# Token stage: a 972-row contraction in 8 chunks of 122 rows, with the patches on ScalarE's DMA queue

**Trace summary.** How to read it: one execution, slowest core, us unless ns; L and a number is a source line. 1 busy time by engine, 2 the same in 40 slices (tenths; PEclk the granted TensorE clock), 3 DMA queues, 4 the chain that set the end, 5 groups by cost and what they waited for, 6 DMA issues and landing times.

```text
span 419.7 us, 6838 instructions
## 1 busy us (share of the span) xinstructions
PE 360.9 (86%) x2510; PEld 316.8 (75%) x2510; DVE 247.4 (59%) x427; ACT 187.0 (45%) x424; POOL 223.8 (53%) x159
## 2 busy tenths in 40 slices
PE   2688496598999999999529999999999999999960
PEld 2588343497898989897417789898898989899960
DVE  3596674873999999997697455533433335321210
ACT  5691046937568668750001443333433334333410
POOL 3693505195866676684103086475756565455340
PEclk9979598556999999999655999999999999999995
DMA  7880002111235343439952299999999999993223
GB/s 232 274 301 9 1 2 72 43 50 64 113 114 168 115 169 114 169 118 379 403 214 64 65 289 299 271 276 296 302 305 293 272 296 278 304 295 58 22 30 52
DMA packets 20198, 75.45 MB, mean 180 GB/s; under 512 B 2965, under 2 KB 10450, under 8 KB 15210
## 3 DMA queue, kind: packets, MB, share of 16 engines
q1 hardware_dynamic: 12978, 67.25, 45.2%
q0 software_dynamic: 7184, 7.72, 11.5%
HBM read 69.67 MB, written 5.74 MB: 180 GB/s over the span
## 4 chain that ended last, share of the span: by engine, by line
PE 79%; DVE 10%; DMA 3%; issue 2%; ACT 2%; POOL 1%; POOLq 1%; SPq 1%; DVEq 0%; ACTq 0%
PE PS L440 73%; DMA work<-in_w_sh 3%; PE PS L714 2%; PE PS L552 1%; PE PS L485 1%; PE PS L715 1%; DVE PS L1179 1%; DVE st L1222 1%; DVE work L1257 1%; DVE work L1418 1%; DVE PS L1312 1%; ACT work L929 0%; DVE h L1241 0%; ACT work L886 0%; DVE h L1340 0%
## 5 line engine op out<-in xcount | busy, mean ns | idle before, releaser
L960 ACT ACTIVATE work<-PS,par 128x128 f32<-128x128 f32 x222 | 61.2, 375 | 116.1 <-PE PS L440 116.1
L440 PE MATMUL PS<-ring,work 72*128 72x144 f32 (+3 forms) x672 | 105.3, 313 | 1.1 <-ACT work L929 1.1
L440 PEld LDWEIGHTS PS<-ring,work 72*128 72x128 f32 (+1 forms) x672 | 99.5, 202 | 6.0 <-issue 1.7
L440 PE MATMUL PS<-work 128*128 128x128 f32 (+4 forms) x732 | 101.4, 310 | 1.2 <-ACT work L929 1.2
L440 PEld LDWEIGHTS PS<-work 128*128 128x128 f32 (+2 forms) x732 | 92.6, 189 | 6.4 <-issue 2.9
L337 POOL TENSOR_TENSOR work<-work 128x1152 f32<-128x1152 f32 x23 | 62.4, 2711 | 28.2 <-DVE work L1318 23.7
L1099 POOL DMA_INDIRECT work<-xn,idx x37 | 43.0, 1161 | 55.8 <-DVE idx L1469 24.6
L1312 DVE TENSOR_TENSOR_SCAN PS<-work,PS 128x1152 f32<-128x1152 f32 x24 | 61.4, 2560 | 10.2 <-PE PS L440 8.8
L1500 DVE COPY work<-PS 128x256 f32<-128x256 f32 x37 | 15.7, 425 | 71.7 <-PE PS L715 71.7
L440 PE MATMUL PS<-work,ring 128*128 128x128 f32 (+1 forms) x480 | 49.6, 289 | 0.6 <-DVE work L1500 0.4
L440 PEld LDWEIGHTS PS<-work,ring 128*128 128x128 f32 (+1 forms) x480 | 46.0, 196 | 3.6 <-issue 0.9
(11 more groups left out here) (165 smaller groups left out, 315.4 us busy)
## 6 DMA issues: line engine op xcount, KB each, us to landing
ring<-in_wx SPq DMA_DIRECT2D x20, 1152.0 KB, 7.7
work<-in_wx SPq DMA_DIRECT2D x17, 1152.0 KB, 7.9
work<-bc SPq DMA_DIRECT2D x24, 576.0 KB, 3.8
work<-in_w_sh SPq DMA_DIRECT2D x2, 1215.0 KB
work<-in_x_t SPq DMA_DIRECT2D x2, 729.0 KB
work<-in_w_sh SPq DMA_DIRECT2D x1, 810.0 KB
win_s<-in_w_in SPq DMA_DIRECT2D x1, 768.0 KB
work<-xn,idx POOLq DMA_INDIRECT x37, 5.4
```

The source lines that it names most:

```text
L440: return pe.matmul(o, a, b, start=start, stop=stop, **k)
L960: act.activation(hT[:, k, m], PS[:, 2 * b + m % 2, (m // 2) * CAP:(m // 2 + 1) * CAP], ACT.Gelu, bias=bias).then_inc(done, 1)
```

**Timings so far.**

- time, median of 3 runs (lowest, highest): 424.32 us (420.13, 424.52)
- profiled execution: time, span: 421.54 us, 419.7 us
- TensorE clock, mean over the span: 0.897 of full speed
- from the start to the last token product: 38.05 us
- share of the span busy: PE, DVE, ACT, POOL: 86%, 59%, 45%, 53%

**Computes.**

```python
x5 = jnp.concatenate([x] + _shifts(x), axis=-1)
tokens = _patchify(x5, PATCH)                       # (16, 36, 3840)
mu = jnp.mean(tokens, axis=-1, keepdims=True)
var = jnp.mean(jnp.square(tokens - mu), axis=-1, keepdims=True)
ln = (tokens - mu) * jax.lax.rsqrt(var + EPS) * gamma + beta
h = jnp.einsum('bnf,fd->bnd', ln, W) + b            # W: 3840 x 192
```

**Change tried.**

```diff
-KC, NKC = 2 * WIN * CH, WIN // 2
+WINDOW = WIN * WIN * CH
+KC, NKC = 122, 8
 LOADS = ((0, 1), (1, 3), (3, 6), (6, NKC))
...
             for g, (lo, hi) in enumerate(LOADS):
                 sp.dma_start(wsh_s[:, lo:hi], w_sh[:, lo:hi]).then_inc(ld_w[g], 16)
-                sp.dma_start(x_s[:, lo:hi], x_t[:, lo:hi]).then_inc(ld_x[g], 16)
...
         @block.scalar
         def _(act):
 
+            for g, (lo, hi) in enumerate(LOADS):
+                act.dma_start(x_s[:, lo:hi], x_t[:, lo:hi]).then_inc(ld_x[g], 16)
             act.wait_ge(ld_gb, 16)
...
-    p = p.transpose(2, 4, 5, 0, 1, 3).reshape(NKC, KC, N).transpose(1, 0, 2)
+    p = np.pad(p.transpose(2, 4, 5, 0, 1, 3).reshape(WINDOW, N), ((0, NKC * KC - WINDOW), (0, 0)))
+    p = p.reshape(NKC, KC, N).transpose(1, 0, 2)
...
-        o = o.reshape(NSH, NKC, KC, -1)
+        o = np.pad(o.reshape(NSH, WINDOW, -1), ((0, 0), (0, NKC * KC - WINDOW), (0, 0))).reshape(NSH, NKC, KC, -1)
```

**Outcome.** The kernel now needs 22.4% more time.

| | before | after |
|---|---|---|
| median (lowest to highest), 4 runs each | 423.81 us (420.13 to 424.52) | 518.06 us (517.83 to 519.02) |
| profiled execution: time, span | 421.54 us, 419.7 us | 517.95 us, 516.0 us |

After to before 1.2244, 95% interval 1.218 to 1.2308: the kernel is 94 us slower. GpSimd's step to the token's inverse standard deviation, which follows the last token product, starts at 134.27 us in place of 40.27 us, so 94.0 us are lost before it, and 2.3 of the 96.3 us between the spans behind it, less than the spread of the runs of before.

What follows compares the result with a forecast made beforehand. It took the third weight group's landing, VectorE's folds, then unbroken TensorE work to the last token product as the bound; 2.4 us removed and 2.3 us added meant no change, 424.2 us, range 420.5 to 427.5.

Steps and rivals of the forecast that it cites:

- The step that failed: Before the third weight group's fold: 1233 KB more to land first, at 273 to 308 GB/s some 4.3 us.
- not 2.3: VectorE's start on the third weight group: about 2.3 us later, from 4.3 us more loading and about 2 us back.
- no wait at all: Last weight group and patches: not waited for, as TensorE runs without a pause to the last token product.
- the ways named for the time to end otherwise: At the weight loads: queues sharing by bytes give 428.1 us; two queues keeping the old landing time give 421.9 us.
- How the two queues share: Patches beside the weights: if queues share by rows, 1647 KB of patches move beside three weight groups of 2745 KB.
- the other case: Queues share by bytes: all 2196 KB of patches pass before the third weight group, 6.2 us later, kernel 428.1 us.
- TensorE's saving of 2.4 us: Last weight group: two chunks in place of three, a third of 6.05 us products and 1.14 us column sums goes.
- That 122 rows cost a product nothing: TensorE's token products: contraction of 122 rows should add no time, as the free size stays.
- The 2 us that two queues were to give back: Weight and patch loads: issue on two queues fills engines sooner, only 0.84 busy before; about 2 us, an estimate.
- ScalarE's issues: Kernel start: ScalarE's four load issues are hidden, since its first weights come at 4.9 us.

**Why the prediction was wrong.**

**The main cause.** A load of 122 rows is served by two of the 16 DMA engines. The changed kernel's weights and patches moved at 53 GB/s with a DMA busy share of 0.13, 2/16, for as long as they ran alone; 6.0 MB at that rate are 113 us, and the last group of weights was folded from 121 us. The rest follows: VectorE waited 96.0 us for weights, TensorE 105.6 us for VectorE, and the kernel took 518.06 us in place of 423.81 us. What shows it:

| rows of a load | queues | DMA share, GB/s while the loads run | third weight group folded from | time |
|---|---|---|---|---|
| 108 (before) | one | 0.84, 273 (12 to 20 us) | 17.29 us | 423.81 us |
| 108 | two | 0.80, 265 (12 to 20 us) | 21.08 us | 427.0 us |
| 122 | two | 0.13, 53 (60 to 90 us) | 101.42 us | 518.06 us |
| 122 | one | 0.13, 53 (60 to 80 us) | 73.39 us | 511.72 us |
| 124 | two | 0.26, 100 (3 to 20 us) | 61.08 us | 465.11 us |
| 112 and 10, as two loads | two | 1.03, 232 (12 to 20 us) | 28.18 us | 431.31 us |
| 126 | two | 0.93, 271 (12 to 20 us) | 22.20 us | 425.61 us |
| 128 | two | 1.02, 416 (12 to 20 us) | 15.90 us | 417.8 us |

122 is 2 x 61, and 2 is the largest number up to 16 that divides it; 124 gives 4, 126 gives 14, 128 gives 16. The shares of 0.13 and 0.26 are those of two and four engines, at 25 to 27 GB/s each. The packets in flight in the traces agree: with 122 rows two, for 97% of the time (60 to 90 us); with 124 rows four, for 90% (3 to 20 us); from 12 to 20 us most often 12 with 108 rows (50%, in the kernel before), 14 with 126 (54%) and 16 with 128 (74%), as other loads share those stretches.

The Trainium skill states this rule on its page "DMA: Bandwidth & Descriptors", section "Why a DMA increments its semaphore by 16 and not by 1": a load runs on the largest number up to 16 that divides the size of the slowest dimension on both sides, 10 for 100 partitions and one for 127. The traces agree at 122 (0.13) and at 124 (0.26).

**The step that failed** is the rate at which the new loads were priced: 1233 KB more ahead of the third group of weights, "at 273 to 308 GB/s", some 4.3 us. That rate was taken from loads of 108 rows and carried to loads of 122, as if it were a property of the chip. At 53 GB/s the third group was folded 84 us later (101.42 against 17.29 us), not 2.3, and the last group, which was to be no wait at all, was waited for another 12.6 us (folded from 121.05 against 24.22 us). The range was drawn around the sharing of two queues, which at the old rate is a matter of a few us, and none of the ways named for the time to end otherwise had the row count in it.

**How the two queues share** was off as well, though it matters less. The forecast let 1647 KB of patches pass before the third group of weights, and named all 2196 KB as the other case. It was the other case: the last patches landed at 95.0 us, the last packet of that group at 100.6 us. At 53 GB/s the 549 KB between the two cases are some 11 us of the 84 (an estimate).

**TensorE's saving of 2.4 us** did not arrive in the changed kernel: with a pause before every group, the last 24 products took 6.00 us, in a stretch with a granted clock of 0.66 (115 to 130 us), as long as 36 took before (6.05 us at 1.00). The mechanism itself was right: with 126 and with 128 rows the last 24 products took 4.09 us. From the third group's first column sums to the last token product TensorE took 14.04 us with nine chunks of 108 rows and the patches on ScalarE's queue (25.97 to 40.01 us) and 11.60 us with eight chunks of 128 (21.04 to 32.64 us), both at a clock of 1.00: 2.4 us less. In the kernel before the same stretch took 15.87 us, at a mean clock of 0.88 (22.18 to 38.05 us), so a comparison with it mixes the saving with the clock.

**That 122 rows cost a product nothing** held, at a granted clock of 1.00: 24 products of 122 rows took 4.09 us when each load was issued as one of 112 rows and one of 10, and 24 of 128 rows took 4.09 us; 36 products took 6.05 us with 108 rows (the last group of before) and 6.04 us with 128 rows (the third group).

**The 2 us that two queues were to give back** are not seen. With 108 rows and the patches alone moved to ScalarE's queue the third group came 3.8 us later (21.08 against 17.29 us) and the kernel took 427.0 us, 1.0107 of before (1.0075 to 1.0139; before took 422.98 us in the runs taken along with it). Moving the patches beside the weights costs this kernel, as the first thing it waits for is weights. The Trainium skill says on the same page, in "Issuing engines are not separate DMA queues", that loads from either queue run on the same 16 engines and interleave; the 265 GB/s on two queues against 273 on one agree.

**ScalarE's issues** were called hidden; in the changed kernel its four took 23.01 us, but its first weights landed only at 32.2 us, so it waited for these and not for its issues.

**What to carry to other kernels.**

Before a tile's row count is changed, look at what divides it: with a largest divisor (up to 16) of 2 or 4 the loads moved 53 and 100 GB/s, with 12, 14 or 16 from 265 to 424 GB/s. So 128 rows, with 5% more bytes in zeros, gave the fastest kernel here (417.8 us, 0.9869 of before, 0.9815 to 0.9923), and 122, chosen to waste least, the slowest. A rate read from a trace belongs to the shape it was read from. A DMA share that stands still at a simple fraction of 16 while an engine waits for a load is the sign to look for.

**What the runs showed that was not expected.**

The number of engines is not all. Loads of 126 rows kept the engines as busy as loads of 128 (1.00 against 1.03 from 3 to 12 us), but moved 281 GB/s against 424; loads of 112 and 10 rows 250 at a share of 1.03. Fully busy engines can thus move half as much, and the share alone does not tell it. The traces show it in the packets: a packet of 11520 bytes, one row of the three-chunk weight load, took 0.43 us with 128 rows and 0.43 us with 122, when two engines ran, but 0.61 us with 126 rows and 0.79 us with 112 and 10 (medians, from 12 to 20 us; with 122 from 60 to 90 us). So 122 rows cost engines and not the speed of one, while 126 and the split loads kept many engines that were each slower. What makes such packets longer, no run here shows; the rows of 112 and of 10 were not tried apart.
